# Order of the first group's second normalisation against the last group's first, on VectorE and POOL

## What was changed

On POOL each gating of a down weight waits for A's second normalisation (n2_done) as well, and A's second 1/sqrt goes ahead of C's first. On VectorE A's residual comes directly behind its centring, and its stats, moments and epsilon follow; C's moments and the centring of the router's weights come while POOL takes A's 1/sqrt; then A's second normalisation, and only then C's epsilon and its -mean/sqrt. No operation is added or taken away, and TensorE's and ScalarE's orders stay.

```diff
                 pool.wait_ge(w2_loaded, 16)
                 pool.wait_ge(rows_done, 1)
+                pool.wait_ge(n2_done, 1)
                 nc.gpsimd.tensor_tensor(w2_gated[:, e], w2[:, e],
                                         rows[:, GATE_B:GATE_B + 1, :].broadcast_to([P, 2, P]), ALU.mult)\
                     .then_inc(w2_ready, 1)
@@ POOL's order
             rstd("z", A)
             add_shift(A)
             split_w1(4)
+            rstd("2", A)
             rstd("1", C)
             gate_w2(0)
-            rstd("2", A)
             gate_w2(1)
@@ VectorE's order
             add_epsilon("z", A)
             stats("1", C)
             center_z(A)
-            moments("1", C)
-            center_gate()
             residual_a(A)
-            add_epsilon("1", C)
             stats("2", A)
             moments("2", A)
             add_epsilon("2", A)
+            moments("1", C)
+            center_gate()
+            normalize("2", A)
+            add_epsilon("1", C)
             mean_part("1", C)
-            normalize("2", A)
             key_value(B)
             scan(B)
             read_state(B)
```

## The computation

```python
mod = (_silu(L0_c) @ L0_wmod).reshape(L0_c.shape[0], 6, 1, -1)
sa, ca, ga, sb, cb, gb = (mod[:, n] for n in range(6))
ga, gb = (2 * (g >= 0) - 1) * jnp.maximum(jnp.abs(g), 0.25)   # for each of the two
h = _layernorm(x) * (1 + ca) + sa                  # layer norm "1"
q, k, v = h @ Wq, h @ Wk, h @ Wv                   # 16 heads of 8 channels
beta = sigmoid(h @ Wbeta + b_beta)
state[t] = beta[t] * state[t - 1] + k[t] * v[t].sum(-1)   # o[t] = q[t] read from the state
y = h + o @ Wo + b_o                               # layer norm "z" with ln_g, ln_b
x = x + ga * (ln_g * (y - mean) * rsqrt(var + EPS) + ln_b)
h = _layernorm(x) * (1 + cb) + sb                  # layer norm "2"
rn = _layernorm(h) * ln_gamma + ln_beta            # layer norm "3", the router's
comb = top 2 of softmax(rn @ gate_w.T)             # 8 experts
x = x + gb * sum_e comb[e] * (gelu(h @ w1[e].T) @ w2[e].T)   # 256 hidden channels
```

## Baseline

| what | value |
|---|---|
| time, median of 3 runs | 88.14 us (87.9 to 88.36) |
| the profiled execution | 87.79 us; span 85.6 us on its slowest core (84.6 to 85.6) |
| PE / DVE / ACT / POOL busy | 94% / 64% / 50% / 31% of the span |
| chain that ended last | PE 81%, POOL 7%, issue 4%, DVE 2%, ACT 2% |
| A's shifted x (xb_tm) ready, its residual begun | 14.86, 15.49 us |
| last projection of B on TensorE ended | 19.37 us |
| another epsilon addition (ve_z of A) | 0.17 us |

### One profiled run, no edit

How to read it: one execution, slowest core, us unless ns; L and a number is a source line. 1 busy time by engine, 2 the same in 40 slices (tenths; PEclk the granted TensorE clock), 3 DMA queues, 4 the chain that set the end, 5 groups by cost and what they waited for, 6 DMA issues and landing times.

```text
span 85.6 us, 1859 instructions; the slowest of 8 cores (84.6 to 85.6 us)
## 1 busy us (share of the span) xinstructions
PE 80.6 (94%) x616; PEld 73.8 (86%) x616; DVE 55.0 (64%) x260; ACT 42.9 (50%) x98; POOL 26.5 (31%) x41
## 2 busy tenths in 40 slices
PE   5999999997999998999999999999999999999960
PEld 5998988545999997999899878999998999999950
DVE  0258497869999498979953686599764327252250
ACT  4315649998607797619324999060007252513600
POOL 4030147699979906107944000300000000000000
PEclk9999999999999999999999999999999999999998
DMA  0998995000000000000010000000000000300001
GB/s 17 200 258 202 311 374 184 4 0 0 0 0 0 11 0 0 0 0 0 0 65 8 0 0 0 0 0 0 8 0 0 0 0 0 122 8 0 4 0 61
DMA packets 1737, 3.93 MB, mean 46 GB/s; under 512 B 320, under 2 KB 960, under 8 KB 1472
## 3 DMA queue, kind: packets, MB, share of 16 engines
q1 hardware_dynamic: 1584, 3.81, 14.8%
q10 hardware_dynamic: 144, 0.01, 0.1%
HBM read 3.29 MB, written 0.52 MB: 45 GB/s over the span
## 4 chain that ended last, share of the span: by engine, by line
PE 81%; POOL 7%; issue 4%; DVE 2%; ACT 2%; DVEq 0%; POOLq 0%
PE down_ps L1198 34%; PE up_ps L1184 8%; PE up_ps L1185 8%; PE up_ps L1187 8%; PE down_ps L1057 7%; PE up_ps L1180 4%; POOL r L344 3%; PE ps L1051 2%; PE ps L1166 2%; PE ps L1138 2%; PE ps L1165 2%; PE ps L1144 2%; PE ps L1047 2%; ACT beta_tanh L468 1%; DVE n_tm L627 1%
## 5 line engine op out<-in xcount | busy, mean ns | idle before, releaser
L507 ACT ACTIVATE hidden_cm<-up_ps 128x256 f32<-128x256 f32 (+1 forms) x48 | 21.2, 458 | 25.6 <-PE up_ps L1187 21.1
L1198 PE MATMUL down_ps<-w_gated,hidden_cm 128*128 128x128 f32 x256 | 31.4, 276 | 0.0
L1198 PEld LDWEIGHTS down_ps<-w_gated,hidden_cm 128*128 128x128 f32 x256 | 30.1, 192 | 0.5 <-issue 0.2
L811 DVE SCALAR_TENSOR_TENSOR x_tm<-down_ps,comb_tm,x_tm 128x128 f32<-128x128 f32 x64 | 18.6, 344 | 13.3 <-PE down_ps L1198 12.9
L1184 PE MATMUL up_ps<-h_hi,w_hi 128*128 128x256 f32 (+1 forms) x40 | 14.6, 366 | 0.0
L344 POOL TENSOR_TENSOR r<-ve,minus_half 128x2 f32<-128x2 f32 (+1 forms) x9 | 7.7, 856 | 21.7 <-DVE ve L619 11.9
L1185 PE MATMUL up_ps<-h_hi,w_lo 128*128 128x256 f32 (+1 forms) x40 | 13.1, 327 | 0.0
L1187 PE MATMUL up_ps<-h_lo,w_hi 128*128 128x256 f32 (+1 forms) x40 | 13.1, 327 | 0.0
L1057 PE MATMUL down_ps<-warm 128*128 128x128 bf16 x96 | 9.2, 262 | 1.1 <-DVE warm L872 1.1
L1057 PEld LDWEIGHTS down_ps<-warm 128*128 128x128 bf16 x96 | 8.3, 124 | 1.9 <-DVE warm L872 1.1
L1187 PEld LDWEIGHTS up_ps<-h_lo,w_hi 128*128 128x128 f32 x40 | 7.5, 188 | 0.7
(11 more groups left out here) (127 smaller groups left out, 101.8 us busy)
## 6 DMA issues: line engine op xcount, KB each, us to landing
w<-in_w1T SPq DMA_DIRECT2D x1, 1024.0 KB, 8.8
w<-in_w2T SPq DMA_DIRECT2D x1, 1024.0 KB, 11.7
attn_in<-in_attn SPq DMA_DIRECT2D x1, 264.0 KB, 4.0
x_tm<-in_x SPq DMA_DIRECT2D x2, 128.0 KB, 5.8
x_tm<-in_x SPq DMA_DIRECT2D x1, 256.0 KB, 4.2
wmod_sb<-in_wmod SPq DMA_DIRECT2D x1, 256.0 KB, 5.4
out<-x_tm SPq DMA_DIRECT2D x2, 128.0 KB, 1.9
out<-x_tm SPq DMA_DIRECT2D x1, 256.0 KB, 2.4
```

The costliest lines, as they stand in the source:

```text
L507: nc.scalar.activation(hidden_of(g, e)[:, f], src, ACT.Gelu).then_inc(gelu_done, 1)
L811: ins = nc.vector.scalar_tensor_tensor(out=x2_tm[:, at], in0=down_ps[:, j % DOWN_BANKS, tile(t)], scalar=comb_tm[:, g.first_tile + t, e:e ...
L1198: ins = nc.tensor.matmul(down_ps[:, j % DOWN_BANKS, tile(t)], hidden_of(g, e)[:, f, tile(t)], w2_gated[:, e, f, :], start=f == 0, stop=f == 1)
```

## Forecast, written ahead of the run

The prediction took TensorE's start of the second group's product with the biased h as the bound: near 21.9 us instead of 20.68, 1.2 us later with little idle to regain it, giving 89.2 us, range 88.5 to 90.0.

## Timing with the edit

Run time went up by 4.4%.

The changed kernel takes 91.97 us (91.74 to 92.3, 6 runs) against 87.97 us for the kernel before beside it: ratio 1.0445, 95% interval 1.0411 to 1.0478. That is 4.00 us slower, beyond the predicted range (88.5 to 90.0 us).

What follows compares the result with a forecast made beforehand.

Steps and rivals of the forecast that it cites:

- nearly all that follows moves with the product: TensorE from the second group's product with the biased h: start near 21.9 us, 1.2 later, little idle to regain it.
- The chain up to the product: Second normalisation done near 18.0 us, last group's 1/sqrt near 18.85, ScalarE's normalisation from 19.75, biased h 21.85, product near 21.9.
- the wait would eat the gain of an earlier second normalisation: First group's tiles done near 18.0 instead of 19.93 us; TensorE, busy until 19.37, can use only 0.5 to 0.6.
- The operation beside a gating: Last group's negated mean times 1/sqrt, after 18.85 us: held to the end of a 0.85 us POOL gating, about 19.7.
- What sets the time behind it: After 20.68 us the waits run almost only through TensorE, so what counts is when its product with biased h starts.
- the later gatings are about in step with what needs them: POOL's gatings end at about 25.7 instead of 24.37 us, about in step with what needs them.
- Slower had the highest chance: Whole kernel: chance 0.82 of slower by over 0.5%, 0.13 within 0.5%, 0.05 faster by over 0.5%.
- the shorter of two lengths of the wait: Without the hold beside a gating, ScalarE starts its normalisation at 19.1 us and the loss is 0.5 to 0.6 us.

## Afterwards

### Why the prediction was wrong

**The main cause, and what was left out.** The prediction gave 89.2 us, a loss of 1.1 us; the kernel lost 4.00 us. Of these, about 2.8 us are TensorE's clock. The last group's first -mean/sqrt comes late, ScalarE waits for it in its program order before it makes the second group's biased h, and TensorE idles 1.91 us for that before its product with the biased h. After this wait the granted clock fell from 1 to 0.50 (1.2 GHz) on three to six of the eight cores in each execution, on one core for 6.8 us; in 6.0 us of these 27 products started, where a core at full clock started 44. The kernel before shows nothing of the kind: in 22 executions no core had a mean clock below 0.994. Cores that kept the clock have a median span of 86.6 us, those with a mean of 0.962 one of 89.6. With the idle time filled by 30 more small products and nothing else changed, the kernel took 89.0 us against 87.81 for the kernel before, no core lost its clock, and the loss was 1.19 us. The step that failed is the sentence that nearly all that follows moves with the product, by 1.2 us: it added the wait and took all work behind it at full clock. The wait itself follows from the product's start, which had been forecast within 0.1 us; its effect on the clock was no term of the sum and no rival, and so was put at nothing without a reason.

The Trainium skill, page "TensorE: Matmul & The Clock Gate", section "What's actually happening", describes a gate that passes half or all of the clock pulses by how busy TensorE has recently been, 1.2 or 2.4 GHz. The trace agrees: a granted clock of 0.50 on core 1 from 23 to 29 us, after the idle time, and 0.998 to 1.00 as the mean of every core once the idle time was filled.

**The chain up to the product: right, but for one size.** The second normalisation was forecast to end near 18.0 us and ended at 18.03; its epsilon took 0.17 us, its two tiles 0.60. The last group's 1/sqrt was to end near 18.85 and ended at 18.89. ScalarE's normalisation was to start at 19.75 and started at 19.64, the product near 21.9 and started at 21.79, against 20.68 before. That the wait would eat the gain of an earlier second normalisation (1.9 us) was right too; TensorE could use a little more of it than the 0.5 to 0.6 us forecast, as it turned the first group's tiles 0.71 us earlier (19.27 instead of 19.98). With nothing but ScalarE's beta and biased h moved ahead of the late normalisation, the time was 88.33 us against 87.81: the order on ScalarE carried the lateness.

**The operation beside a gating: right in kind, a little too long.** The last group's -mean/sqrt on VectorE was forecast to last until a gating of 0.85 us on POOL ended. It took 0.68 us instead of 0.15 and ended at 19.60, with the gating beside it (18.86 to 19.58). The 0.85 us was a mean over seven gatings, one of which took 1.64 us; most take 0.73. With the gatings held until the operation was done it took 0.16 us, and the kernel 88.61 us. The Trainium skill, page "GPSIMD Engine Reference", section "Specifications", says that GpSimd shares its SBUF interfaces with VectorE and contends with operations in a two-port mode or with two SBUF inputs; this operation reads two tensors from SBUF, and the trace agrees: 0.68 us beside a gating, 0.16 us without.

**What sets the time behind it: wrong, and hidden.** The prediction held that the start of the product with the biased h decides, and that the later gatings are about in step with what needs them. In the changed kernel the product and the router's 1/sqrt are both 1.1 us late, so it could not be told which of them counts. With the last group's part put back to its old place and the rest of the change kept, the product came 0.43 us earlier than before the change and the kernel took 87.92 us, no gain: the router's 1/sqrt on POOL stood behind the gatings and was 0.14 us late. Over the kernels whose clock held, it was late by 1.11, 0.97, 0.57 and 0.14 us, and the loss was 1.19, 0.80, 0.52 and 0.11 us. The traces of core 0 show the way: the first group's additions of the experts wait for the router's weights, and TensorE's down product of the third expert waits until VectorE has added the first. There TensorE lost its lead in the two kernels in which its product with the biased h had come early: from up to 0.49 us ahead to 0.10 us late with the last group put back, and from 0.06 us ahead to 0.52 us late with ScalarE's order changed. So an earlier product alone wins nothing, and the gatings are not in step with what needs them. In the changed kernel itself both have a part in the 1.10 us by which the router's 1/sqrt is late: the router's minus_square on VectorE, which it hangs on, starts 1.02 us late behind the product and is then held to the end of the last gating, 0.53 us instead of the 0.16 it took in the kernel with the gatings held longer. How much of the 1.2 us each would cost alone was not measured.

**Range and chances.** Slower had the highest chance, rightly, and for a cause that the runs bear out. The low end of the range, 88.5 us, is the shorter of two lengths of the wait; no term for the clock stands behind the high end, 90.0 us.

### What to carry to other kernels

When a change makes TensorE wait in a place where it did not, price the wait twice: its length, and what TensorE's next products cost at the lower clock on the slowest core; here the second was more than twice the first (about 2.8 against 1.2 us), and 30 small products more in the gap removed it. A wait of 1.39 us at the same place had no such price. Before something is moved back in one engine's order, look at what stands behind its reader in the reader's own order. And a gain of one start time is worth nothing while a second chain, here POOL's gatings, the router's 1/sqrt behind them and the additions that need the router's weights, is due at the same time.

### What the runs showed of the hardware that was not expected

A wait of 1.91 us of TensorE was followed by half the clock on 30 of 56 core spans and not on the other 26, with the same program. In the profiled execution all eight cores show the wait, at 1.90 or 1.91 us, and four of them lost their clock. In the kernel with a wait of 1.39 us at the same place none of 56 core spans shows it, with one of 0.46 us none of 80. What decides between cores with the same wait was not found. The stretch at half clock came in two sizes: 6.8 us on core 1, with a mean clock of 0.962 over its span, and 3.4 us on core 4, with 0.981 (its windows from 23.5 to 25, 25 to 27 and 27 to 28 us had 0.61, 0.50 and 0.88, so 1.17, 2.00 and 0.24 us at half). An operation of VectorE on 128x2 values, 0.15 us by itself, took 0.68 us beside a gating of 128x256 values on POOL. The gatings themselves differ: on core 0 of the changed kernel one of the eight took 1.64 us and the others 0.72 to 0.90.
